# A 17-tap convolution as three half-length ones, and a new order of the slot, in a four-layer graph kernel

### What does this kernel compute?

```python
def layer0(x, adj):                       # convolution, message passing, GRU
    h = relu(bn1(conv1d(x, conv1_w)))                     # kernel size 1
    x_conv = relu(bn2(conv1d(h, conv2_w, pad=8)) + x)     # 17 taps, along the 512 nodes
    s = x @ w_se.T + b_se                                 # 3 features
    A = exp(-dist(s, s)) * adj
    x_nmp = A @ relu(x @ w_msg.T + b_msg)
    return gru(concat(x_conv, x_nmp), x)                  # gates r, z, n
def layer1(x, adj):                       # attention
    X = leaky(x @ W_lin + b_lin); q = leaky(x @ W_q); k = leaky(x @ W_k)
    A = adj * sigmoid(q @ k.T / sqrt(128)); d = A.sum(-1) ** -0.5
    return (d[:, None] * A * d[None, :]) @ X
def layer2(x, adj):                       # hyperbolic: log map, sum over neighbours, exp map
    return project(expmap0(adj @ logmap0(x)))
def layer3(x, adj):                       # graph convolution
    A = adj + eye(512); d = (A.sum(-1) + 1e-8) ** -0.5
    return relu((d[:, None] * A * d[None, :]) @ (x @ W.T + b))
for layer in (layer0, layer1, layer2, layer3):
    x = layernorm(x + layer(x, adj))
```

### Which lines change?

The nodes of each graph are put in another order on the host: the even ones first, then the odd ones (the store undoes it). With even and odd nodes as two half-length signals, even taps E and odd taps O, the convolution is computed by three half-length convolutions: O on the sum of the two signals (HS, 8 taps), and E - O on each signal (9 taps each). Each has 256 columns; the result of the first is added to both halves of the others. The weights E - O and the splits of all three sets are formed at the start, and VectorE forms HS and its two parts for every graph.

The order of the slot changes on all engines. On TensorE, the last linear layer and the attended sum come after the gates, ahead of the next graph's messages; VectorE's residuals of layers 1 and 3 move into the next slot. The factors of the distances go to bank K0 instead of F1, the support sum comes after the attention, and the first norm is applied by VectorE instead of ScalarE. The GRU's output is computed as (n * w) - (w - 2) * x, with x's factor formed ahead of n, instead of 2x + (n - x) * w.

```diff
-        H1 = sb("H1", [P, N])
-        H1H, H1L = sb("H1H", [P, PADDED], F32R), sb("H1L", [P, PADDED], F32R)
+        H1 = sb("H1", [P, 2, PADDED])
+        H1H, H1L = sb("H1H", [P, 2, PADDED], F32R), sb("H1L", [P, 2, PADDED], F32R)
+        HS = sb("HS", [P, PADDED])
+        HSH, HSL = sb("HSH", [P, PADDED], F32R), sb("HSL", [P, PADDED], F32R)
...
-            split(W_CONV2, W_IH, 2)
+            V.tensor_tensor(less_even, even[:, P:EVEN * P], odd, ALU.subtract)
+            V.tensor_tensor(less_odd, even[:, 0:ODD * P], odd, ALU.subtract).then_inc(s_leading, 1)
+            split(S_EVEN, even[:, 0:P], 3)
+            split(S_EVEN + P, less_even, 4).then_inc(s_split, 1)
             rest_of_h1(1, 0)
             stacked(1)
+            split(S_ODD, less_odd, 5)
+            split(S_ODD + ODD * P, even[:, ODD * P:EVEN * P], 6).then_inc(s_split, 1)
+            split(S_SUM, odd, 7).then_inc(s_split, 1)
+            sum_of_h1(1, 0)
...
+            def sum_of_h1(count, previous):
+                dve.wait_ge(ev["h1_ready"], count)
+                V.tensor_tensor(HS[:, 0:PADDED - 1], H1[:, 1, 0:PADDED - 1], H1[:, 0, 1:PADDED], ALU.add).then_inc(
+                    ev["hs_ready"], 1)
...
+                V.tensor_copy(HSH[:, 0:PADDED - 1], HS[:, 0:PADDED - 1]).then_inc(ev["hsh_ready"], 1)
...
+                V.tensor_tensor(HSL[:, 0:PADDED - 1], HS[:, 0:PADDED - 1], HSH[:, 0:PADDED - 1].bitcast(F32),
+                                ALU.subtract).then_inc(ev["hsl_ready"], 1)
...
+            def conv_part(n):
+                dve.wait_ge(ev["conv2_sum"], n["f"])
+                dve.wait_ge(ev["xcopy"], n["f"])
+                V.scalar_tensor_tensor(phased(XC), twice(K2[:, 0:PH]), SC[:, 1:2], phased(XT), ALU.mult,
+                                       ALU.add).then_inc(ev["xconv_part"], 1)
...
-            def taps(a, b):
+            def taps(at_col, a, b, out, high, low, count):
                 for k in range(a, b):
-                    for i, (w, h) in enumerate(((WH, H1H), (WH, H1L), (WL, H1H))):
-                        last = mm(CONV[:, :], w[:, W_CONV2 + k * P:W_CONV2 + (k + 1) * P], h[:, k:k + N],
-                                  start=(k == 0 and i == 0), stop=(k == TAPS - 1 and i == 2))
+                    for i, (w, h) in enumerate(((WH, high), (WH, low), (WL, high))):
+                        last = mm(out, w[:, at_col + k * P:at_col + (k + 1) * P], h[:, k:k + PH],
+                                  start=(k == 0 and i == 0), stop=(k == count - 1 and i == 2))
```

The order of a slot on TensorE (`body`), and on VectorE at the places that the text speaks of:

```diff
-                first_taps(n)
+                if not n["first"]:
+                    messages(n)
                 distances01(n)
-                taps(2, 4)
                 if mid:
                     state_by_nodes(n)
                 distances23(n)
-                messages(n)
-                taps(4, 9)
+                first_taps(n)
+                even_taps(8, EVEN)
...
+                odd_taps(0, 2)
                 if mid:
                     first_norm_by_features(n)
+                odd_taps(2, 4)
+                if mid:
+                    projections(n)
+                odd_taps(4, EVEN).then_inc(ev["conv2_done"], 1)
+                if mid:
+                    attention(n)
                 if rear:
                     support(n)
-                if mid:
-                    projections(n)
-                taps(9, 12)
-                if mid:
-                    attention(n)
                 summed_messages(n)
-                taps(12, 14)
+                sum_taps(n)
                 own_gates(n)
-                taps(14, 16)
+                reset_gate_of_x(n)
+                gates_of_messages(n)
+                if mid:
+                    attention_degree(n)
                 if rear:
                     last_aggregation(n)
-                if mid:
-                    attention_degree(n)
-                taps(16, TAPS).then_inc(ev["conv2_done"], 1)
-                reset_gate_of_x(n)
-                gates_of_messages(n)
-                if rear:
-                    last_linear(n)
-                if mid:
-                    attended(n)
                 reset_gate_of_conv(n)
                 if following:
+                    factors(n["f_next"], n["m"])
                     first_conv(n["f_next"], n["f"])
-                    factors(n["f"])
                 update_gate(n)
                 if following:
                     own_squares(n["f_next"])
                 new_gate(n)
+                if rear:
+                    last_linear(n)
+                if mid:
+                    attended(n)
...
+                if mid:
+                    first_norm_stats(n)
+                if rear:
+                    first_residual(n, n["r"], n["r_prev"])
+                if mid:
+                    first_norm(n)
+                if rear:
+                    second_norm_moments(n["r"])
+                message_sum(n)
+                if not n["first"]:
+                    sum_of_h1(n["f"], n["f_prev"])
```

More of the change, by code:

```diff
@@ L16 @@
 HALF = TAPS // 2
-PADDED = N + 2 * HALF
+EVEN, ODD = TAPS - HALF, HALF
+PH = N // 2
+EDGE = HALF // 2
+PADDED = PH + 2 * EDGE
 LN_EPS = 1e-5
@@ L31 @@
 W_SPLIT = W_HH + 3 * P
+W_ODD = W_CONV2 + EVEN * P
+S_CONV2 = W_CONV2
+S_SUM, S_EVEN, S_ODD = S_CONV2, S_CONV2 + ODD * P, S_CONV2 + (ODD + EVEN) * P
+S_IH = S_ODD + EVEN * P
+S_HH = S_IH + 6 * P
+S_ALL = S_HH + 3 * P
 F_MSG, F_LIN, F_Q, F_K, F_OUT = (k * P for k in range(5))
@@ L187, in spread, with phased, twice, inner @@
             return v.unsqueeze(2).to_broadcast([P, C, P])
+        def phased(t):
+            return t[:, :].rearrange("p (s n) -> p s n", s=2)
+        def twice(t):
+            return t.unsqueeze(1).to_broadcast([P, 2, PH])
+        def inner(t):
+            return t[:, :, EDGE:EDGE + PH]
         def chunked(t):
@@ L248, in store @@
                 sp.wait_ge(ev["out_ready"], every(count))
-                sp.dma_start(out_d[graph].rearrange("(c p) d -> p c d", p=P), OUT[:, :, :]).then_inc(
+                sp.dma_start(out_d[graph].rearrange("(h p s) d -> p s h d", p=P, s=2), OUT[:, :, :].rearrange("p (s h) d -> p s h d", s=2)).then_inc(
                     ev["out_stored"], 16)
@@ L268, in loads @@
                     sp.wait_ge(ev["deg_ready"], n["r"])
+                    if static and t == 1:
+                        sp.wait_ge(s_split, 4)
                     sp.dma_start(ADJN[:, :, :], adj_d[last].rearrange("(c p) n -> p c n", p=P)).then_inc(
@@ L338, in body @@
                     rstd(0, n["m"])
-                    shift(0, ROW[0], n["m"])
                 if rear:
+                    second_norm_powers(n["r"])
                     degree_power(n)
                     norm_power(n)
+                if not isinstance(t, int) or t >= 3:
+                    rstd(3, n["r_prev"])
+                    shift(3, ROW[3], n["r_prev"])
+                if rear:
                     rstd(2, n["r"])
@@ L521, in body @@
                 act.wait_ge(ev["agg0_done"], n["f_prev"])
-                exps(n, 0, 2)
+                exps(n, 0, C)
+                keep_x(n)
+                if rear:
+                    degrees(n)
+                if mid:
+                    first_norm_by_features(n)
+                messages(n)
+                if mid:
+                    queries_and_keys(n)
                 if rear:
@@ L623, in _, with split @@
             V = nc.vector
-            V.memset(H1H[:, :].bitcast(F32), 0.0)
+            V.memset(H1H[:, :, :].bitcast(F32), 0.0)
             V.memset(X1T[96:P, :], 1.0)
-            V.memset(H1L[:, :].bitcast(F32), 0.0).then_inc(s_set, 1)
-            def split(first, last, count):
-                V.tensor_copy(WH[:, first:last], W[:, first:last]).then_inc(s_leading, 1)
+            V.memset(H1[:, :, :], 0.0)
+            V.memset(H1L[:, :, :].bitcast(F32), 0.0).then_inc(s_set, 1)
+            def split(at_col, src, count):
+                last = at_col + src.shape[1]
+                V.tensor_copy(WH[:, at_col:last], src).then_inc(s_leading, 1)
                 dve.wait_ge(s_leading, count)
-                V.tensor_tensor(WL[:, first:last], W[:, first:last], WH[:, first:last].bitcast(F32),
-                                ALU.subtract).then_inc(s_split, 1)
+                return V.tensor_tensor(WL[:, at_col:last], src, WH[:, at_col:last].bitcast(F32), ALU.subtract)
             dve.wait_ge(s_first_w, 16)
-            split(0, W_CONV2, 1)
+            split(0, W[:, 0:W_CONV2], 1).then_inc(s_split, 1)
             dve.wait_ge(s_const, 48)
@@ L724, in tangent_norm, with gated, kept_state @@
                                        ALU.mult).then_inc(ev["nrm_ready"], 1)
[L726 to L730, removed]
-                V.tensor_tensor(NG[:, :], NG[:, :], WG[:, :], ALU.mult).then_inc(ev["gate_e"], 1)
-                dve.wait_ge(ev["gate_e"], n["m"])
-                V.scalar_tensor_tensor(Y[:, :], XT[:, :], 2.0, NG[:, :], ALU.mult, ALU.add).then_inc(
-                    ev["y_ready"], 1)
```

(134 more changed lines are left out.)

186 lines of the change are left out of this document (82 added, 104 removed).

### What did one profiled run look like?

One profiled execution on the slowest core, in us unless ns is written; L12 is line 12 of the kernel. 1 busy time (PEld: TensorE's weight loads), 2 busy tenths in 40 slices (PEclk: granted clock), 3 DMA queues, 4 the chain that ended last, 5 costly groups with the idle time before them and its releaser, 6 DMA issues.

```text
span 817.6 us, 11746 instructions
## 1 busy us (share of the span) xinstructions
PE 754.8 (92%) x3552; PEld 538.8 (66%) x3552; DVE 575.5 (70%) x1945; ACT 436.9 (53%) x941; POOL 145.8 (18%) x166
## 2 busy tenths in 40 slices
PE   5999999999999999999999999999999999998743
PEld 3667767676776767677676767777676777756531
DVE  6255778676777867677786867687686768775666
ACT  4363827457283746728374663838466372833441
POOL 0000122122111212212121221212121111221221
PEclk9999999999999999999999999999999999998886
DMA  5333330423333032333304133330413233011000
GB/s 193 116 116 104 104 116 13 128 92 118 114 105 126 13 134 84 128 103 115 116 18 145 68 128 103 115 116 28 149 54 128 103 115 116 2 52 65 1 13 26
DMA packets 46582, 75.29 MB, mean 92 GB/s; under 512 B 4064, under 2 KB 12768, under 8 KB 46432
## 3 DMA queue, kind: packets, MB, share of 16 engines
q1 hardware_dynamic: 46560, 75.02, 27.4%
HBM read 70.82 MB, written 4.19 MB: 92 GB/s over the span
## 4 chain that ended last, share of the span: by engine, by line
PE 70%; ACT 19%; issue 5%; DVE 4%; POOL 1%; DMA 0%; ACTq 0%; SPq 0%; POOLq 0%; DVEq 0%
PE K L1177 13%; PE CONV L1208 12%; PE F L1295 7%; PE K L1322 7%; PE C L1288 6%; PE C L1217 5%; PE F L1217 5%; ACT X L392 5%; ACT A L430 4%; PE F L1145 2%; PE F L1196 2%; PE F L1277 2%; PE K L1170 2%; PE K L1310 2%; PE K L1275 2%
## 5 line engine op out<-in xcount | busy, mean ns | idle before, releaser
L1208 PE MATMUL CONV<-H1H,WH 128*128 128x512 f32 x272 | 119.1, 438 | 6.4 <-DVE H1L L692 6.3
L1208 PE MATMUL CONV<-H1L,WH 128*128 128x512 f32 x272 | 107.6, 396 | 0.0
L1208 PE MATMUL CONV<-H1H,WL 128*128 128x512 f32 x272 | 107.4, 395 | 0.0
L312 POOL TENSOR_TENSOR RSTD<-VEPS,POW 128x4 f32<-128x4 f32 x48 | 50.1, 1044 | 271.1 <-DVE VEPS L674 271.1
L1208 PEld LDWEIGHTS CONV<-H1H,WH 128*128 128x128 f32 x272 | 51.6, 190 | 26.6 <-issue 16.3
L495 ACT ACTIVATE G<-K 128x512 f32<-128x512 f32 x16 | 9.6, 597 | 108.5 <-PE K L1322 108.4
L1288 PE MATMUL C<-QT,KT 128*128 128x512 f32 x128 | 59.9, 607 | 0.7 <-ACT BIG L435 0.7
L1208 PEld LDWEIGHTS CONV<-H1L,WH 128*128 128x128 f32 x272 | 51.7, 190 | 12.7 <-issue 3.8
L1208 PEld LDWEIGHTS CONV<-H1H,WL 128*128 128x128 f32 x272 | 51.5, 189 | 12.0
L1177 PE MATMUL K<-XS,BIG 128*128 128x128 f32 x496 | 58.0, 275 | 0.0
L1295 PE MATMUL F<-A,MSG 128*128 128x512 f32 x128 | 57.5, 592 | 0.0
(11 more groups left out here) (236 smaller groups left out, 1740.4 us busy)
## 6 DMA issues: line engine op xcount, KB each, us to landing
ADJF<-in_adjT SPq DMA_DIRECT2D x16, 1024.0 KB, 5.3
ADJN<-in_adj SPq DMA_DIRECT2D x16, 1024.0 KB, 5.2
ADJM<-in_adjT SPq DMA_DIRECT2D x15, 1024.0 KB, 5.2
ADJR<-in_adjT SPq DMA_DIRECT2D x14, 1024.0 KB, 5.2
X_IN<-in_xT SPq DMA_DIRECT2D x16, 256.0 KB, 2.5
out<-OUT SPq DMA_DIRECT2D x16, 256.0 KB, 2.3
BIG<-in_weights SPq DMA_DIRECT2D x1, 1088.0 KB, 5.6
BIG<-in_weights SPq DMA_DIRECT2D x1, 576.0 KB, 8.6
```

The costliest lines, as they stand in the source:

```text
L312: nc.gpsimd.tensor_tensor(RSTD[:, row, :], VEPS[:, row, :], POW[:, 0, :], ALU.pow).then_inc(ev[f"ln{layer}_rstd"], 1)
L1208: last = mm(CONV[:, :], w[:, W_CONV2 + k * P:W_CONV2 + (k + 1) * P], h[:, k:k + N], start=(k == 0 and i == 0), stop=(k == TAPS - 1 and i = ...
```

### What were the times without the change?

| | |
|---|---|
| median of 3 runs | 819.48 us (819.34 to 819.93) |
| the profiled execution, its span | 819.74 us, 817.6 us |
| TensorE products busy | 754.8 us, 92% of the span, 3552 instructions |
| TensorE weight loads busy | 538.8 us, 66% |
| VectorE busy | 575.5 us, 70%, 1945 instructions |
| ScalarE busy | 436.9 us, 53%, 941 instructions |
| GpSimd busy | 145.8 us, 18% |
| chain of work that ended last | TensorE 70%, ScalarE 19%, issue 5%, VectorE 4% |

### Faster or slower?

Faster: a run takes 1.6% less time than it did.

The changed kernel takes 808.02 us (807.42 to 808.44, 4 runs) where the kernel before took 819.7 us in the same session: ratio 0.9844, 95% interval 0.9831 to 0.9858.

What follows compares the result with a forecast made beforehand. The prediction took TensorE to bound the kernel: 819.5 - 35 (convolution) - 6 (waits) + 10 (VectorE's added work) + 3 (start) = 791.5 us; it predicted 791 us, range 772 to 815.

Steps and rivals of the forecast that it cites:

- TensorE as the bound: In one steady slot TensorE is busy 46.25 of 47.43 us, so its starts plus a few short waits set the length.
- The convolution's saving: 78 half-length products at 0.125 us instead of 51 at 0.235: 2.2 us less a graph, 35 us over 16 graphs.
- The waits at the slot's start: TensorE's idling for H1L (6.3 us) and STR (3.4 us), mostly covered by the moved steps: 6 us off.
- VectorE's added work: Tap sums, second convolution residual and first norm add about 2.5 us a slot on VectorE; allowed 0.6 us a slot, 10 us.
- The way to slower: Longer VectorE queue leaves TensorE waiting 3 us a slot, giving 835 us; chance of slower 0.14.
- The start: Splitting nine more weight blocks and forming differences before the first graph delays the start by about 3 us.

### Why was the prediction right in direction and wrong in size?

The main cause of the small gain: in the new order the loop that sets the length of a slot runs through VectorE's in-order list up to the rest of the next graph's input (XL), which stands behind the scaled attention there, and from XL through TensorE to the transposes of the state; TensorE's saving in the convolution runs beside that list. With XL moved ahead of the scaled attention alone the kernel took 795.0 us instead of 808.0, and the slot 45.26 us instead of 46.18. With a third of the convolution's products left out, 3.1 us of TensorE a slot, it took 809.4 us: no gain, and where the granted clock was 1.00 the slot was 46.21 us, no shorter than with them. Of the 16.5 us between forecast and measurement some 11 lie in the slots (a net 31 us off were forecast there, 19.7 measured) and 5.9 in the drain.

- **TensorE as the bound, with the slot as the sum of its starts and a few short waits: wrong after the change.** This was the step that failed. It fits the kernel before, where TensorE was 70% of the chain that ended last. Afterwards it was 35%, and VectorE 28%. From XL 10.9 us of TensorE lead to the transposes of the state, from there 35.3 us of VectorE's list to the next XL, and that is the slot of 46.2 us; the taps lie beside the second part.
- **The convolution's saving, put at 2.2 us a graph: right, and a little low.** A 256-column product starts every 0.119 us, so 78 take 9.3 us against 12.0, which is 2.7 us less. With the half-length convolution alone, in the old order of the slot, the kernel took 794.6 us and a slot fell by 2.1 us: 25.9 us gained. So the rest of the change gave about 13.6 us back, nearly what moving XL alone regains (13.0 us).
- **The waits at the slot's start, put at 6 us less by moving the last linear layer and the attended sum there: right for these waits, and incomplete.** In the steady slots TensorE no longer waits for H1L (6.3 us in all before) or STR. But the two moved steps, 4.4 us of TensorE, had stood ahead of the products that need XL. XL is done 16.4 us after the start of the message sum, as before (16.3); TensorE wants it after 15.7 us instead of 19.9, and now waits 0.69 us a slot for it.
- **VectorE's added work, allowed at 0.6 us a slot: mis-sized.** The saving of 2.7 us and some 0.6 us of removed waits make 3.3 us a slot; the slot fell by 1.25, so about 2.0 us a slot came back, 0.69 as the wait for XL and some 0.6 as that for FS (the scaled operand of the last aggregation, which VectorE forms); of the rest, most is in the attention's scores, whose eight products took 4.28 us from start to start instead of 3.53. The work was costed as an amount and not by its place. One added operation of VectorE, 0.60 us on its list, lengthened the slot by 0.49 us. The way to slower, in which VectorE's list costs 3 us a slot, named the mechanism; its size lay between that and the allowance.
- **The start, put at 3 us: right, partly by luck.** The first graph's message sum starts 2.8 us later. With the half-length convolution alone, in the old order, it starts 5.8 us later, so the new order, which takes the taps later, seems to hide about half of what the splits and differences cost.
- **The drain was not in the sum.** It became 5.9 us longer: 3.9 us up to the attended sum of the last graph's slot, and 2.0 us behind it. In that slot TensorE keeps an order in which it stands for VectorE's sums, 1.42 and 0.99 us, and behind that the last aggregation took 5.37 us instead of 3.68, at a granted clock of 0.65. With that order brought in line with the loop's the kernel took 803.7 us, and 3.8 us of the 5.9 were gone, some 2.1 for the order and 1.7 for the clock. The other 2.0 us lie behind that attended sum, where TensorE's 205 products were busy for 44.7 us instead of 42.8 at a granted clock of 0.74 against 0.78, while VectorE's work was the same (48.2 and 48.3 us). Why the clock is lower there stays open.

The forecast slot would have been 47.43 - 2.2 - 0.4 + 0.6 = 45.4 us. The changed kernel with XL moved reaches 45.26, and the convolution alone 45.34.

Left open: which of the moved steps (first norm, residuals, gates) makes VectorE late for FS, and whether leaving the last linear layer and the attended sum ahead of the gates would have covered XL as well. None was undone by itself.

### What carries over to other kernels?

When a change relieves the busiest engine and loads the next one, add up the loop anew: follow the second engine's list, in order, from the step that releases it to the step that the first engine waits for, and see whether the saved work lies inside that loop or beside it. Work moved to cover one wait may have been covering another: look at what stood behind it. In an in-order list, an operation that another engine waits for belongs ahead of one that itself waits, if its own inputs are there. A new order of a pipelined loop has to be carried into the unrolled drain as well.

### What did the runs show of the hardware?

- A reduced-precision product costs in proportion to its columns here: 0.235 us at 512 and 0.119 us at 256, with new weights each time.
- A fall of TensorE's granted clock can come on top of waits, and the same waits do not always bring it. In the last graph's slot, behind waits of 1.42 and 0.99 us, an aggregation of eight passes took 5.37 us instead of 3.67, at a granted clock of 0.65: part of it ran at 1.2 instead of 2.4 GHz, which cost 1.7 us. With one VectorE operation added to each slot the same waits, 1.43 and 0.99 us, were followed by 3.67 us at 1.00; with XL moved, waits of 1.40 and 0.98 us were followed by 6.75 us.
- The same was seen within the loop when a third of the convolution's products was left out. Waits of about 0.3 and 0.99 us stood ahead of the aggregation in every steady slot; where the granted clock of the slot was 0.96 it was 46.8 to 46.96 us long, and where it was 1.00, 46.21. So taking work from TensorE made some slots longer.
